# Down projection of a small mixture-of-experts layer: tokens stationary, or weights stationary

**Trace summary.** How to read it: one execution, slowest core, us unless ns; L and a number is a source line. 1 busy time by engine, 2 the same in 40 slices (tenths; PEclk the granted TensorE clock), 3 DMA queues, 4 the chain that set the end, 5 groups by cost and what they waited for, 6 DMA issues and landing times.

```text
span 191.7 us, 3346 instructions
## 1 busy us (share of the span) xinstructions
PE 135.0 (70%) x1188; PEld 112.6 (59%) x1188; DVE 97.5 (51%) x415; ACT 83.9 (44%) x228; POOL 27.3 (14%) x36
## 2 busy tenths in 40 slices
PE   0604994858776039910437299999996999999994
PEld 0403752737565036900324195898986788999983
DVE  0686288872358753365988720268177531221230
ACT  4023334576659841058518750037342543354200
POOL 8230210517000000000031000520250200000000
PEclk9999998557658855555556667599999999999999
DMA  5800693960000000000000000000000000000011
GB/s 184 255 0 1 201 251 84 208 215 7 3 3 0 0 0 0 0 2 0 0 0 0 2 3 0 0 0 2 3 0 0 0 3 0 0 5 0 0 55 55
DMA packets 8351, 7.39 MB, mean 39 GB/s; under 512 B 2016, under 2 KB 6656, under 8 KB 8336
## 3 DMA queue, kind: packets, MB, share of 16 engines
q1 hardware_dynamic: 7872, 6.54, 12.6%
q10 hardware_dynamic: 464, 0.66, 1.0%
HBM read 6.63 MB, written 0.56 MB: 37 GB/s over the span
## 4 chain that ended last, share of the span: by engine, by line
PE 55%; DVE 19%; ACT 17%; issue 3%; DMA 3%; POOL 1%; SPq 0%; DVEq 0%; POOLq 0%
PE bank L1410 17%; PE bank L1247 4%; PE bank L1386 4%; ACT qk L957 4%; PE bank L1387 3%; PE bank L1388 3%; PE bank L1228 3%; DMA xin<-x 3%; PE bank L1216 2%; PE bank L1294 2%; PE bank L1325 2%; PE bank L1307 2%; PE bank L1406 2%; PE bank L1330 1%; PE bank L1367 1%
## 5 line engine op out<-in xcount | busy, mean ns | idle before, releaser
L1410 PEld LDWEIGHTS bank<-wdn,probT 128*128 128x128 f32 x176 | 23.5, 210 | 1.5 <-issue 1.0
L1386 PE MATMUL bank<-x3hi,whi 128*128 128x512 f32 (+1 forms) x40 | 17.9, 447 | 8.5 <-ACT probT L1007 4.6
L1410 PE MATMUL bank<-wdn,probT 128*128 128x128 f32 x176 | 23.8, 293 | 0.0
L1007 ACT ACTIVATE probT<-bank,col 128x512 f32<-128x512 f32 (+1 forms) x24 | 15.1, 649 | 18.0 <-PE bank L1388 17.9
L1007 ACT ACTIVATE prob<-bank,col 128x512 f32<-128x512 f32 (+1 forms) x16 | 10.0, 635 | 21.6 <-PE bank L1388 21.5
L1387 PE MATMUL bank<-x3hi,wlo 128*128 128x512 f32 (+1 forms) x40 | 16.0, 401 | 0.0
L1388 PE MATMUL bank<-x3lo,whi 128*128 128x512 f32 (+1 forms) x40 | 16.0, 401 | 0.0
L1216 PE MATMUL bank<-cst,xn 128*128 128x128 f32 x16 | 4.1, 424 | 16.5 <-DVE xn L369 9.4
L1386 PEld LDWEIGHTS bank<-x3hi,whi 128*128 128x128 f32 x40 | 8.3, 207 | 10.9 <-issue 5.9
L1410 PE MATMUL bank<-wdn,prob 128*128 128x128 f32 x112 | 14.1, 278 | 0.0
L1216 PEld LDWEIGHTS bank<-cst,xn 128*128 128x128 f32 x16 | 3.1, 220 | 17.5 <-DVE xn L369 17.2
(11 more groups left out here) (212 smaller groups left out, 285.2 us busy)
## 6 DMA issues: line engine op xcount, KB each, us to landing
wraw<-w_up SPq DMA_DIRECT2D x5, 256.0 KB, 3.8
wdn<-w_down SPq DMA_DIRECT2D x5, 256.0 KB, 7.2
gain<-gain_dram SPq DMA_DIRECT2D x4, 256.0 KB, 5.3
wf<-w_f SPq DMA_DIRECT2D x1, 514.0 KB, 6.6
xin<-x SPq DMA_DIRECT2D x2, 256.0 KB, 4.3
xres<-x SPq DMA_DIRECT2D x8, 64.0 KB, 4.7
out<-xn SPq DMA_DIRECT2D x4, 128.0 KB, 1.9
prob<-w_ada ACTq DMA_DIRECT2D x1, 384.0 KB, 4.4
```

Source lines behind the costliest of these rows:

```text
L1007: act(hT[k % 2][:, g, c, live], bk(g, UP_BANKS[g][n])[:, live], ACT.Gelu_apprx_tanh, bias=col[:, K_EB1 + e * FC + c:K_EB1 + e * FC + c + 1 ...
L1386: mm(z, hi[:, c * P:(c + 1) * P], xhi, start=True, stop=False)
L1410: last = mm(d, hT[k % 2][:, g, c, t * P:(t + 1) * P], wdn[e][:, c, :], start=c == 0 and e < E, stop=c == FC - 1)
```

**Starting point.**

| What | Value |
|---|---|
| Time of three runs, median (lowest to highest) | 187.51 us (186.71 to 190.1) |
| Span of the profiled execution (no separate time of its own was kept) | 191.7 us |
| PE matmuls, busy | 135.0 us, 70% of the span |
| DVE busy | 97.5 us, 51% |
| ACT busy | 83.9 us, 44% |
| POOL busy | 27.3 us, 14% |
| Mean granted PE clock | 0.804 of full speed |
| Matmuls of the line of `down`, share of the chain of work that ended last | 17% of the span |
| PE busy from 150 to 180 us | 30.0 of 30 us, granted clock 1.00 |

**Task.**

```python
# x: (32, 32, 128); D = 128, H = 512, E = 4 experts, TOP_K = 2, one shared expert
x = x + _L0_cond_ref(x, ...)      # attention and feed-forward, hyperbolic maps
x = x + _L1_cond_ref(x, ...)      # the part that the change touches:

def _L1_cond_ref(context_c, ...):
    B, L, D = context_c.shape
    L_head = L_wrist = L // 3
    ...
    gate_in = jnp.concatenate([full_agg, hp_agg, wp_agg], axis=-1)   # means over tokens
    gate_logits = gate_in @ gate_w + gate_b
    ...
    topk_w, topk_i = jax.lax.top_k(gate_scores, K)
    topk_w = topk_w / (topk_w.sum(axis=-1, keepdims=True) + 1e-08)
    ...
    mask[1, L_head:L_head + L_wrist] = 0.0
    mask[2, :L_head] = 0.0
    for e in range(E):
        h = jax.nn.gelu(context_c @ ew1[e] + eb1[e], approximate=True)
        y = h @ ew2[e] + eb2[e]
        out = out + w_be[:, e][:, None, None] * mask[e][None, :, None] * y
    shared = jax.nn.gelu(context_c @ sw1 + sb1, approximate=True) @ sw2 + sb2
    return out + shared
```

**Change tried.**

`down` takes the 128 x 128 chunk of down weights as the stationary operand and moves the group's tokens in `hT` as one matmul of 512 columns, so that results have features on partitions; the biases are then one value per partition and are added on DVE. The accumulator `acc` starts as high plus low part of x3, made by DVE (`residual`), and the bias and identity matmuls are gone. The gate weights are spread by DVE to 16 x 64, and one matmul with ones makes them rows of 64 columns on all partitions; DVE multiplies with them by a broadcast along the tokens. A masked expert (1 and 2) works on 352 tokens instead of 384. The order of PE, ACT and DVE is redone around it, and the output leaves in the layout of `acc` and is put in order on the host. The input `sels` is gone.

```diff
+C_ID, C_HM, C_TRI, C_TINY, C_EPS, C_LNA, C_MOVE, C_END = 0, 128, 132, 148, 149, 150, 151, 279
 SORTED = [*range(SEG), *range(2 * SEG, S), *range(SEG, 2 * SEG)]
-LIVE = [(0, 4), (0, 3), (1, 4), (0, 4), (0, 4)]
-
-S_SEL, S_WM, S_B2, S_END = 0, 512, 1024, 1152
-
-K_COND, K_BADA, K_EB1, K_GW, K_TW = 0, 32, 36, 56, 68
-K_END = 76
+LIVE = [(0, S), (0, S - SEG), (SEG, S), (0, S), (0, S)]
+
+K_COND, K_BADA, K_EB1, K_GW, K_TW, K_B2 = 0, 32, 36, 56, 68, 76
+K_END = 81
...
         qexp = sb("qexp", [P, NG, TG * BT, HG, S])
+        spent = qexp[:, 0].rearrange("p r h s -> p (r h s)")
+        acc = spent[:, 0:NG * GT].rearrange("p (g n) -> p g n", g=NG)
+        part = spent[:, NG * GT:(NG + 1) * GT]
         prob = sb("prob", [P, NG, NHG, GT])
...
-        gw = sb("gw", [GB, NG, E + 1])
-        wtok = bst[:, 0].rearrange("p t k -> p (t k)")[:, 0:E * TILES].rearrange("p (e t) -> p e t", e=E)
-        wtT = kT[0:E + 1]
+        gw = sb("gw", [GB, NG, E, GB])
+        wrow = sb("wrow", [P, NG, E, GB])
...
         SEQ = [[0, E, 1, 2, 3], [0, 1, 2, 3, E]]
-        UP_BANKS = [[0, 1, 2, 0] + [2, 0] + [1, 2, 0] * 5, [0, 1, 2] * 7]
-        DOWN_BANKS = [[[1, 1]] + [[3, 3]] * E, [[3, 3]] * E + [[3, 0]]]
-
-        def half_tiles(g, i):
-            return slice(g * TG + i * TG // 2, g * TG + (i + 1) * TG // 2)
+        UP_BANKS = [0, 1, 2, 0] + [2, 0] * 2 * E
+        DOWN_BANKS = [1, 3, 1, 3, 1]
+
+        def live(e):
+            return slice(LIVE[e][0] * GB, LIVE[e][1] * GB)
+
+        def half(i):
+            return slice(i * GT // 2, (i + 1) * GT // 2)
...
-                    sp.wait_ge(s["moe_acc"][g], E + 1 + (i if SEQ[g][E] == E else 0))
-                    sp.dma_start(out[half_tiles(g, i)].rearrange("t p d -> p t d"),
-                                 x3[:, half_tiles(g, i), :]).then_inc(s["stored"], 16)
+                    sp.wait_ge(s["moe_out"][g], i + 1)
+                    sp.dma_start(out[g][:, half(i)], acc[:, g, half(i)]).then_inc(s["stored"], 16)
             sp.wait_ge(s["stored"], 16 * 2 * NG)
...
-                v.wait_ge(s["gw_ready"], 1)
-                nc_v.tensor_scalar(gw[:, g, 0:E], L(4), gs[:, g, 4:5], None, ALU.mult).then_inc(s["w_ready"][g], 1)
-
-            def token_weights(g):
-
-                v.wait_ge(s["gate_mm"][g], nth(GATES, "token"))
-                nc_v.tensor_tensor(wtok[:, :, T(g)].rearrange("p e t -> p t e"),
-                                   bk(g, 3)[:, 8:8 + E * TG].rearrange("p (t e) -> p t e", e=E),
-                                   cst[:, C_WM:C_WM + TG * E].rearrange("p (t e) -> p t e", e=E),
-                                   ALU.mult).then_inc(s["wtok_ready"][g], 1)
-
-            def token_rows(g):
+                nc_v.scalar_tensor_tensor(gw[:, g], L(4).unsqueeze(2).broadcast_to([GB, E, GB]), gs[:, g, 4:5],
+                                          cst[0:GB, C_ID:C_ID + GB].unsqueeze(1).broadcast_to([GB, E, GB]),
+                                          ALU.mult, ALU.mult).then_inc(s["w_ready"][g], 1)
+
+            def weight_rows(g):
 
                 v.wait_ge(s["gate_mm"][g], nth(GATES, "rows"))
-                v.wait_ge(s["sels_in"], 16)
-                nc_v.tensor_tensor(wtT[:, g, :], bk(g, 3)[0:E + 1, :], sel[0:E + 1, S_WM:S_WM + GT],
-                                   ALU.mult).then_inc(s["wtT_ready"][g], 1)
+                nc_v.tensor_copy(wrow[:, g], bk(g, 3)[:, 8:8 + E * GB].rearrange("p (e b) -> p e b", e=E)) \
+                    .then_inc(s["wrow_ready"][g], 1)
+
+            def residual(g):
+
+                v.wait_ge(s["x3lo_ready"][g], 1)
+                step(nc_v.tensor_tensor(acc[:, g, :], x3hi[:, g, :].bitcast(f32), x3lo[:, g, :].bitcast(f32), ALU.add))
 
             def accumulate(g, k):
 
                 e = SEQ[g][k]
-                if k:
-                    v.wait_ge(s["moe_acc"][g], k)
-                if e < E:
-                    v.wait_ge(s["wtok_ready"][g], 1)
-                banks = DOWN_BANKS[g][k]
-                for i, b in enumerate(banks):
-                    v.wait_ge(s["moe_y"][g], 2 * k + 2 if banks[0] == banks[1] else 2 * k + i + 1)
-                    y = bk(g, b)
-                    if e < E:
-                        for t in range(max(i * TG // 2, LIVE[e][0]), min((i + 1) * TG // 2, LIVE[e][1])):
-                            w = wtok[:, e, g * TG + t:g * TG + t + 1]
-                            if k:
-                                last = nc_v.scalar_tensor_tensor(x3[:, g * TG + t, :], y[:, t * D:(t + 1) * D], w,
-                                                                 x3[:, g * TG + t, :], ALU.mult, ALU.add)
-                            else:
-                                last = nc_v.tensor_scalar(x3[:, g * TG + t, :], y[:, t * D:(t + 1) * D], w, None, ALU.mult)
-                    else:
-                        a = 0 if b == 0 else i * GT // 2
-                        h = x3[:, half_tiles(g, i), :].rearrange("p t d -> p (t d)")
-                        last = nc_v.tensor_tensor(h, y[:, a:a + GT // 2], h, ALU.add)
-                    if i == 1 or (k == E and e == E):
-                        last.then_inc(s["moe_acc"][g], 1)
+                b2 = col[:, K_B2 + e:K_B2 + e + 1]
+                y = bk(g, DOWN_BANKS[k])
+                settle()
+                if e == E and k == E:
+                    for i in range(2):
+                        v.wait_ge(s["moe_y"][g], k + 1 + i)
+                        yy = bk(g, DOWN_BANKS[k - i])
+                        nc_v.scalar_tensor_tensor(acc[:, g, half(i)], yy[:, half(i)], b2, acc[:, g, half(i)],
+                                                  ALU.add, ALU.add).then_inc(s["moe_out"][g], 1)
+                    return
+                v.wait_ge(s["moe_y"][g], k + 1)
+                if e == E:
+                    nc_v.scalar_tensor_tensor(acc[:, g, :], y[:, :], b2, acc[:, g, :], ALU.add, ALU.add) \
+                        .then_inc(s["moe_acc"][g], 1)
+                    v.wait_ge(s["moe_acc"][g], k + 1)
+                    return
+                v.wait_ge(s["wrow_ready"][g], 1)
+                n = LIVE[e][1] - LIVE[e][0]
+                cut = lambda z: z.rearrange("p (s b) -> p s b", b=GB)
+                nc_v.scalar_tensor_tensor(cut(part[:, live(e)]), cut(y[:, live(e)]), b2,
+                                          wrow[:, g, e, :].unsqueeze(1).broadcast_to([P, n, GB]),
+                                          ALU.add, ALU.mult).then_inc(s["moe_acc"][g], 1)
+                v.wait_ge(s["moe_acc"][g], k + 1)
+                if k == E:
+                    for i in range(2):
+                        nc_v.tensor_tensor(acc[:, g, half(i)], acc[:, g, half(i)], part[:, half(i)],
+                                           ALU.add).then_inc(s["moe_out"][g], 1)
+                    v.wait_ge(s["moe_out"][g], 2)
+                else:
+                    step(nc_v.tensor_tensor(acc[:, g, live(e)], acc[:, g, live(e)], part[:, live(e)], ALU.add))
...
             modulate(1, 1)
-            token_weights(0)
+            weight_rows(0)
             weigh_gram(1)
             stage_y(1)
             clamp_y(1, 1)
-            accumulate(0, 0)
+            residual(0)
             hidden_norm(1)
             modulation(1)
-            token_rows(0)
             hidden_clamp(1)
             feed_forward(1)
             branch_out(1, 1, "ff_ready", R_BF2, x1)
-            accumulate(0, 1)
+            accumulate(0, 0)
             stage_squares(1, 1)
             branch_norm_late(1, 1)
+            accumulate(0, 1)
             mobius(1, 1, x1, x3)
             accumulate(0, 2)
             x3_low(1)
@@ -819,13 +823,13 @@
             gate_logits(1)
             accumulate(0, 3)
             gate_weights(1)
-            token_weights(1)
-            token_rows(1)
+            weight_rows(1)
+            residual(1)
+            accumulate(0, 4)
             accumulate(1, 0)
             accumulate(1, 1)
             accumulate(1, 2)
             accumulate(1, 3)
-            accumulate(0, 4)
             accumulate(1, 4)
...
             def gelu(g, k, first=0, end=FC):
                 if k >= 2:
-                    a.wait_ge(s["moe_y"][g], 2 * k - 2)
+                    a.wait_ge(s["moe_y"][g], k - 1)
                 e = SEQ[g][k]
-                live = slice(LIVE[e][0] * P, LIVE[e][1] * P)
                 for c in range(first, end):
                     n = k * FC + c
                     a.wait_ge(s["moe_up"][g], n + 1)
-                    act(hT[k % 2][:, g, c, live], bk(g, UP_BANKS[g][n])[:, live], ACT.Gelu_apprx_tanh,
+                    act(hT[k % 2][:, g, c, live(e)], bk(g, UP_BANKS[n])[:, live(e)], ACT.Gelu_apprx_tanh,
                         bias=col[:, K_EB1 + e * FC + c:K_EB1 + e * FC + c + 1]).then_inc(s["moe_h"][g], 1)
...
-            def token_weights(g):
-                pe.wait_ge(s["sels_in"], 16)
+            def weight_rows(g):
                 pe.wait_ge(s["w_ready"][g], 1)
-                for t in range(TG):
```

(218 more changed lines are left out.)

13 lines of the change are left out of this document (1 added, 12 removed).

**Outcome.** Faster: a run takes 5.8% less time than it did.

The changed kernel took 175.66 us (median of 4 runs, 175.04 to 177.51) against 188.81 us for the kernel before in the same comparison (186.71 to 190.86): a ratio of 0.9417, 95% interval 0.9357 to 0.9476. In a second comparison on another occasion it took 174.66 us (173.09 to 177.47) against 189.89 us, ratio 0.919, interval 0.9058 to 0.9323. The ratios compare only executions within 1.5% of the fastest of their kernel, so 0.9417 stands for a gain of some 11 us where the medians, which take in slower executions, differ by 13.2 us. The forecast was 176.5 us, range 173.5 to 181.

A forecast was written before the change was run, and what follows sets the result against it. PE was taken to set the end from about 115 us on. Removed PE work of 12.9 us, less 1.9 us coming back as waits, gave 187.5 - 12.9 + 1.9 = 176.5 us, range 173.5 to 181.

The forecast's parts named there:

- The bias and identity matmuls: Shared expert on PE: removing these matmuls, 0.78 us a tile over eight tiles, gives 6.2 us.
- The swap itself: Down products on PE: four of 512 columns take 3.45 us against 3.57 us, 0.7 us over six full experts.
- 352 columns for 384: Four masked experts on PE: fewer columns give an estimated 1.9 us over both projections.
- PE's wait for the gate weights: Group 1, between gate and weight rows: about 3.1 us of matmuls against DVE's 4.6 us, PE idles some 1.5 us.
- a wait for the split x3: PE waits for the split x3 in the new order, losing another 0.4 us.
- DVE's new work stays hidden: DVE, each expert: two operations of 512 columns replace four of 128 and stay hidden.
- the clock: Expert stage: 512-column f32 products and idle gaps halve the granted clock, about 190 us and more; chance of slower 0.02.

**Why the prediction was right, and what its sum left out.**

The main cause of the gain is matmul work taken off an engine that bound the last third of the kernel. PE was busy 10.00 of 10 us there and still is, while DVE and ACT had room. The bias matmul and the two identity matmuls of the shared expert took 0.84 us a tile. With them and the 512-column row matmul of the gate weights alone left out of the kernel before, and no operand swapped, it took 178.5 us against 188.9 us (by the ratio 0.956, some 8 us less). Its last stretch, from the end of group 1's quadratic matmuls to PE's last matmul, shrank by 7.8 of the 10.3 us that the whole change saves there (63.1 to 52.8 us).

Point by point:

- **The size of the gain.** Forecast 11.0 us, to 176.5 us; measured 13.2 us in medians, to 175.66 us from 188.81 us (some 11 us by the ratio 0.9417), and 15.2 us in a second comparison (174.66 from 189.89 us). That the time was met to 0.8 us is in part luck: the forecast started from the median of three executions, 187.51 us, and the medians of before that were measured with more executions are 188.8 to 190.9 us.
- **The bias and identity matmuls**, put at 0.78 us a tile and 6.2 us in all: the mechanism held, and the term was a little small. A tile went from 1.73 to 0.895 us, 6.7 us in all.
- **The swap itself**, put at 0.7 us: held. Four 512-column matmuls take 3.45 us where sixteen products of 128 columns took 3.57. With the new products cut into four, a full chunk stayed at 0.86 to 0.89 us.
- **352 columns for 384**, put at 1.9 us over both projections: held. A masked expert's down product went from 2.68 us to 2.37 us and an up matmul from 0.175 to 0.162 us, over four masked experts 1.24 + 0.62 us. It holds only because the columns moved in one piece: cut into four of 88 they took 0.86 us a chunk instead of 0.59, as long as 512.
- **PE's wait for the gate weights**, put at 1.5 us lost: held, 1.41 us. With the weight-row matmul of group 1 moved three matmul groups later on PE, the last stretch became 1.5 us shorter and the kernel took 173.5 us. The further 0.4 us put down to a wait for the split x3 did not come; 0.24 us went on a wait for a GELU of ACT instead.
- **DVE's new work stays hidden**: held. DVE's busy time went from 97.5 to 99.6 us, and PE is followed by 0.48 us of DVE at the end.
- **The missing term: an old idle time.** The sum left out that PE had waited 1.85 us for group 1's x3 before. DVE's program made x3 after the accumulation of group 0's shared expert, for which DVE waited 3.60 us. It was the order and not the length of that product: without the bias and identity matmuls it took 3.58 instead of 6.9 us, DVE's wait was down to 0.28 us, and PE still waited 1.84 us. In the new order DVE takes that accumulation after the norm of group 1's branch, and the wait is gone.
- **The missing term: the clock.** The forecast named the clock only as a danger to the new kernel, and in the traces it was the kernel before that paid. Its profiled run was at half clock from 117.3 to 124.1 us without an idle gap on PE; the gram matmul took 2.01 us against 1.05 us after, and the second half of a down product 3.31 against 1.72 us. Together with an earlier rise of the clock this is 2.8 us of the 16.3 us between the two spans. Another 0.8 us is the row matmul of group 0, 1.75 us there and 0.95 us at full clock, and 0.7 us an up product that ran at half clock before and at full clock after. So some 4.3 us of the 16.3 are clock.
- **What the falls of the clock hang on** is shown in part. Five traces have all four small gate matmuls of a group, ten gates in all; after seven of them the clock fell within 1.1 to 2.9 us. With one or none of the four left, no fall followed any of ten gates. With the four put back as mere work, the new kernel took 180.25 us, 10.7 us under before's median in its comparison where the changed kernel lay 13.2 and 15.2 us under, so 2.5 to 4.5 us were lost for 2.0 us of work; its trace has a fall after each group's gate. With one left of four, the old kernel took 187.9 against 190.9 us in medians, but the fastest executions lay 1.1 us apart for 1.5 us of work, so that test does not show a saving beyond the work.

Summed by stretches, the change of the span is: start of the last phase 0.6 us later; 6.6 us less up to the end of the quadratic matmuls, of which 2.4 are gate matmuls (0.8 of it clock), 2.8 the clock and 1.4 one up product that moved to later; 10.3 us less after that. The last figure is made up of 6.9 - 3.5 us for each of two shared experts (6.9 us), 1.5 us of group 1's gate matmuls, 1.9 us by the 352 columns and 0.4 us by the swap for the other full experts, 1.85 us of old idle time, less 1.65 us of new idle time (1.41 and 0.24) and the 0.7 us of the moved up product: 10.2 us.

What stays open: two falls, at 137.4 us in the second trace of before and at 138.3 us in the kernel without bias and identity matmuls, followed PE's idle time of 1.85 us and not a small matmul, and that idle time is also gone from the new kernel. How much of the clock's part belongs to it was not tested. A run of small matmuls does not suffice either: sixteen records of 1 column each, 1.7 us in all, end group 1's quadratic matmuls in every kernel, and no fall followed them in any of the ten traces. Each variant has a trace or two. The Trainium skill, page "TensorE: Matmul & The Clock Gate", section "What's actually happening", says that the clock's gate watches activity on its own free-running time base, so that the same kernel meets it at different phases in different runs; the two traces of the kernel before, with their falls at different places, agree.

**What to carry to other kernels.**

Where an engine is full and its neighbours are not, look for matmuls that only move or add: a bias row, an identity that adds a residual, a broadcast of weights. Put features on partitions so that the bias becomes one value a partition, and give the additions to the idle engine; that was worth most here, and swapping operands nearly nothing by itself. Count PE time by the columns that a matmul moves, but check short ones: here an f32 matmul of 88 columns took as long as one of 128. Look at the granted clock of every stretch before medians of two kernels are compared; here each fall of 3.4 us cost about 1.7 us, and more of them stood behind small gate matmuls than elsewhere.

**What was not expected of the hardware.**

- PE's granted clock fell from 1.00 to 0.50 with no idle gap in its records. Ahead of seven of the nine falls behind 113 us stood 1 to 2 us of matmuls that move 1 to 8 columns each, which took 0.12 us a record whether they moved 1 or 4. But sixteen records of 1 column at the end of the quadratic matmuls were followed by no fall in ten traces. A fall lasted 3.3 to 3.4 us, or twice that in the first trace of before (6.8 us).
- Cut to 88 columns, an f32 matmul took 0.215 us, as long as one of 128 columns. So 352 columns cost 0.59 us in one piece and 0.86 us in four.
- Executions of one and the same kernel spread over 6.8 us (186.68 to 193.48 us) on one core, with a mean granted clock of 0.842 in the fastest and 0.804 in the slowest.
